# A separate program copy, with its own schedule, for the first two of sixteen sequences

## The edit

The first iteration of the loop (sequences 0 and 1) is written out ahead of the loop, with tables that say per pair which squares, scales, rounds, spreads, roots and loads it does. The first norm batch has pairs 0 and 1 and the test features, the second pairs 2 and 3, the third pairs 4 and 5; later batches have six pairs as before. Six squares are done before the pairs, the other ten that make up the lead of 16 in pairs 0 to 7. The loads, label DMAs and small DMAs of the start have another order. The test features' rest moves, for sequence 0, from GpSimd to VectorE. The work on the previous sequence's maps is left out of sequence 0, where there is none. The diff, cut to its core:

```diff
--- before.py
+++ after.py
@@ -38,6 +38,18 @@
+FIRST = [(0, 2), (2, 4), (4, 6)]
+BATCHES = len(FIRST) - 1
+SQUARES = {0: (6, 7, 8), 1: (9, 10, 11)} | {q: (8 + 2 * q, 9 + 2 * q) for q in range(2, 8)}
+LOADS = {0: (9, 10, 11), 1: (12, 13), 2: (14, 15), 3: (16, 17), 4: (18,)} | {q: (2 * q + 9, 2 * q + 10) for q in range(5, 11)}
+SPREADS = {0: (), 1: (4, 5), 2: (), 3: (), 4: (6, 7, 8)}
+SCALES = {0: (2,), 1: (3,), 2: (4,), 3: (5,), 4: (6, 7)}
+ROUNDS = {0: (), 1: (2,), 2: (3,), 3: (4,), 4: (5,), 5: (6, 7)}
+NORMS = {0: None, 1: 1, 4: 2}
+ROOTS = {0: 2, 2: 3, 5: 4}
+KEEPS = {1: 2, 3: 3, 6: 4}
...
@@ -203,6 +215,19 @@
             for s in range(TWO):
                 yield s, s // NMEM, s % NMEM // U, s % U
+        def ahead(table, by, n2, s):
+            return [n2 * TWO + k for k in table.get(s, (s + by,))] if isinstance(n2, int) else [n2 * TWO + (s + by)]
+        def early(table, n2, s):
+            return isinstance(n2, int) and s <= max(table)
+        def sequences_of(eng, body):
+            body(0)
+            with eng.Fori(1, NSEQ // 2) as n2:
+                body(n2)
         def either(eng, sequences):
             eng.wait_ge(hot_ready, 1)
...
@@ SyncE: the queue before the pairs @@
+                sp.sem_inc(done, 2 * many)
+            sp.dma_start(te_raw, te_v[0]).then_inc(te_in, 16)
+            load(0, 0, 0)
+            load(1, 1, 0)
             sp.dma_start(tempc[:, :], temp.rearrange("(o t) -> o t", o=1).broadcast_to((P, 1))).then_inc(const_in, 16)
-            sp.dma_start(te_raw, te_v[0]).then_inc(te_in, 16)
-            sp.dma_start(up[:, :, :], c_up.rearrange("p (k y) -> p k y", k=3)).then_inc(const_in, 16)
-            sp.dma_start(ways[:, :, :].rearrange("p k x -> p (k x)"), c_along.broadcast_to((WL, 5 * GX * UPS))).then_inc(const_in, 16)
-            for q in range(U):
-                load(q, q, 0)
             labels_of(lab_first, 0)
-            for q in range(U, RAW - 2):
-                load(q, q, 0)
-            sp.wait_ge(lab_sum, 1)
-            for q in range(RAW - 2, RAW):
-                load(q, q, 0)
+            load(2, 2, 0)
+            load(3, 3, 0)
+            keep_roots(0, 0, 0, U + 1)
+            kept(1)
+            spread_test(0)
+            spread(0, 0)
+            spread(1, 0)
             keep_labels(0, 0)
-            keep_roots(0, 0, 7)
+            load(4, 4, 0)
+            load(5, 5, 0)
             sp.wait_ge(labd_out, 32)
             for q in range(LABELS):
                 spread_labels(q, 0)
-            sp.wait_ge(rk_out, 64)
-            spread_test(0)
-            for q in range(SPREAD):
-                spread(q, 0)
-
-            with sp.Fori(0, NSEQ // 2) as n2:
+            keep_roots(1, 0, *FIRST[1])
+            load(6, 6, 0)
+            kept(2)
+            spread(2, 0)
+            spread(3, 0)
+            load(7, 7, 0)
+            load(8, 8, 0)
+            sp.dma_start(up[:, :, :], c_up.rearrange("p (k y) -> p k y", k=3)).then_inc(tables_in, 16)
+            sp.dma_start(ways[:, :, :].rearrange("p k x -> p (k x)"), c_along.broadcast_to((WL, 5 * GX * UPS))).then_inc(tables_in, 16)
+
...
@@ ScalarE @@
             square_test(0)
-            for q in range(SQUARE):
+            for q in range(4):
                 square(q, q, 1)
             round_test(0, 0)
-            for q in range(ROUND):
-                round_up(q, q)
+            round_up(0, 0)
+            for q in range(4, U):
+                square(q, q, 1)
+            round_up(1, 1)
 
...
+                        if early(SQUARES, n2, s):
+                            squares = [(k, k, k // RAW + 1) for k in SQUARES[s]]
+                        else:
+                            squares = [(q + SQUARE, s + SQUARE, n2 * (TWO // RAW) + ((s + SQUARE) // RAW + 1))]
+                        rounds = [(k, k) for k in ROUNDS[s]] if early(ROUNDS, n2, s) else [(q + ROUND, s + ROUND)]
+                        square(*squares[0])
                         exps(q, s, par, 1, guarded)
+                        if len(rounds) > 1:
+                            round_up(*rounds[0])
+                        if len(squares) > 1:
+                            square(*squares[1])
                         exps(q, s, par, 2, guarded)
-                        round_up(q + ROUND, s + ROUND)
+                        if rounds:
+                            round_up(*rounds[-1])
                         exps(q, s, par, 3, guarded)
+                        if len(squares) > 2:
+                            square(*squares[2])
...
@@ GpSimd @@
             add_test(0)
-            for q in range(SQUARE):
+            for q in range(4):
                 add(q, q)
-            for q in range(SCALE):
+            for q in range(2):
                 scale(q, q, 1)
-            rest_test(0, 0)
-            with pool.Fori(0, NSEQ // 2) as n2:
+            for q in range(4, U):
+                add(q, q)
...
+                    if early(SQUARES, n2, s):
+                        if s == 4:
+                            scale(6, 6, 2)
+                        for k in SQUARES[s]:
+                            add(k, k)
+                    else:
+                        add(q + SQUARE, s + SQUARE, n2 * (TWO // U))
+                    if early(SCALES, n2, s):
+                        k = SCALES[s][-1]
+                        scale(k, k, k // RK + 1)
+                    else:
+                        scale(q + SCALE, s + SCALE, n2 * (TWO // RK) + ((s + SCALE) // RK + 1))
...
@@ VectorE @@
-            dve.wait_ge(const_in, 48)
+            dve.wait_ge(const_in, 16)
             dve.tensor_scalar(hot[:, :], tempc[0:1, :], tempc[0:1, 0:1], LIMIT * LIMIT, ALU.mult, ALU.is_gt).then_inc(hot_ready, 1)
+            for step in range(RSQ):
+                inverse_root(0, step)
             add_labels(lab_first, 0)
             for step in range(RSQ):
-                inverse_root(0, step)
+                inverse_root(1, step)
             for k in range(2 * CC):
                 scale_test(0, k // 2, k % 2)
-            for q in range(ROUND):
+            dve.wait_ge(te_rounded, 1)
+            dve.tensor_tensor(te_lo[:, 0:CC * PIX], te_sc.rearrange("p c k -> p (c k)"), te_hi[:, 0:CC * PIX].bitcast(F32),
+                              ALU.subtract).then_inc(te_ready, 1)
+            for q in range(2):
                 take_rest(q, q)
-            for step in range(RSQ):
-                inverse_root(1, step)
             dve.wait_ge(inited, 12)
...
-                            if t == 2:
-                                take_rest(q + ROUND, s + ROUND)
-                            if u >= 3 and (u - 3) * JT + t < RSQ:
-                                inverse_root(n2 * (TWO // U) + (s // U + 2), (u - 3) * JT + t)
-                        if i == 0 and u == 1:
+                            if t == 1 and len(rests) > 1:
+                                take_rest(*rests[0])
+                            if t == 2 and rests:
+                                take_rest(*rests[-1])
+                            if not early(ROOTS, n2, s) and u >= 3 and (u - 3) * JT + t < RSQ:
+                                inverse_root(n2 * (TWO // U) + (s // U + (2 + BATCHES)), (u - 3) * JT + t)
+                        if early(ROOTS, n2, s) and s in ROOTS:
+                            for step in range(RSQ):
+                                inverse_root(ROOTS[s], step)
+                        if i == 0 and u == 1 and not first:
                             finish(n, 1 - par)
...
@@ TensorE @@
+            def norm_first(batch, test):
+                row, end = FIRST[batch]
+                pe.wait_ge(added, end)
+                if test:
+                    pe.wait_ge(te_added, 1)
+                if batch:
+                    pe.wait_ge(root, batch * RSQ)
+                rows = [*range(row, end), *([U] if test else [])]
+                for r in rows:
+                    for g in range(4):
+                        at = slice(g * JP, (g + 1) * JP)
+                        mm = pe.matmul(n_bank[32 * g:32 * g + 32, 0:JP], first7[:, :] if r == 0 else hots[:, 31 - r:63 - r],
+                                       te_ss[:, at] if r == U else sumsq[:, r, at], start=(r == row), stop=(r == rows[-1]))
+                mm.then_inc(normed, 1)
...
-            pe.wait_ge(const_in, 48)
+            pe.sem_inc(lined, 2)
             pe.wait_ge(inited, 9)
-            norm(0, 0, 0)
-            norm(1, U, None)
-            with pe.Fori(0, NSEQ // 2) as n2:
+            norm_first(0, True)
+            norm_first(1, False)
+            def pairs(n2):
                 for s, par, i, u in slots():
                     q, n = n2 * TWO + s, n2 * 2 + par
                     if i == 0 and u == 0:
                         pe.wait_ge(te_ready, n + 1)
                     for t in range(JT):
                         scores(q, s, par, t)
-                    if u == 2:
+                        if isinstance(n2, int) and s == 0 and t == 1:
```

(175 more changed lines are left out.)

1 line of the change is left out of this document (removed).

## What the kernel has to compute

```python
tr = transpose(train_feats).reshape(nseq, c, nmem * p2)        # c = 256, p2 = 22*22 = 484
te = transpose(test_feat).reshape(nseq, c, p2)
tr = tr / sqrt(einsum('bij,bij->bj', tr, tr))[:, None, :]
te = te / sqrt(einsum('bij,bij->bj', te, te))[:, None, :]
sim = einsum('bij,bik->bjk', te, tr)
sim = sim.reshape(nseq, p2, nmem, p2).transpose(2, 0, 1, 3)
p = softmax(softmax_temp * sim, axis=3)
pmt_down = einsum('mnij,mnj->mni', p, bilinear(train_labels, (22, 22)).reshape(nmem, nseq, p2))
pmt = bilinear(pmt_down.reshape(nmem, nseq, 22, 22), (88, 88))
mean, std = pmt.mean(axis=0), pmt.std(axis=0, ddof=1)
out = exp(20 / (1 + std ** 2) - 20) * mean + x
```

## Baseline

| what | value |
|---|---|
| time, median of 3 runs | 2769.84 us (2768.72 to 2771.37) |
| profiled execution: time, its span | 2770.78 us, 2769.0 us |
| TensorE busy | 2684.9 us (97%) |
| VectorE, ScalarE, GpSimd busy | 2470.3 (89%), 2104.3 (76%), 1963.1 us (71%) |
| stretch 20 to 40 us: TensorE busy, DMA share | 4.44 us, 0.83 |
| stretch 60 to 80 us: TensorE, VectorE busy | 20.00, 17.59 us |
| stretch 432 to 519 us: TensorE, VectorE busy | 86.29, 78.72 of 87 us |
| first norm batch's matmuls start | 18.74 us |
| first inverse root starts | 21.85 us |

### Its profile

One profiled execution on the slowest core, in us unless ns is written; L12 is line 12 of the kernel. 1 busy time (PEld: TensorE's weight loads), 2 busy tenths in 40 slices (PEclk: granted clock), 3 DMA queues, 4 the chain that ended last, 5 costly groups with the idle time before them and its releaser, 6 DMA issues.

```text
span 2769.0 us, 59766 instructions
## 1 busy us (share of the span) xinstructions
PE 2684.9 (97%) x15694; PEld 2204.8 (80%) x15694; DVE 2470.3 (89%) x5463; ACT 2104.3 (76%) x4887; POOL 1963.1 (71%) x1216
## 2 busy tenths in 40 slices
PE   3999999999999999999999999999999999999996
PEld 2888888888888888888888888888888888888885
DVE  3998998999989998899989989899899998999896
ACT  4777777777777777777777777777777777777775
POOL 5676766767677676776767667676776767777675
PEclk9999999999999999999999999999999999999998
DMA  6766667676666766677666676766667676776764
GB/s 224 195 187 195 176 181 211 181 196 178 187 184 179 194 183 198 177 202 196 188 190 180 185 203 182 197 178 188 181 180 193 187 196 177 198 201 186 194 178 129
DMA packets 245972, 520.08 MB, mean 188 GB/s; under 512 B 40808, under 2 KB 175696, under 8 KB 245561
## 3 DMA queue, kind: packets, MB, share of 16 engines
q1 hardware_dynamic: 245561, 515.55, 66.9%
HBM read 511.93 MB, written 3.51 MB: 186 GB/s over the span
## 4 chain that ended last, share of the span: by engine, by line
PE 85%; issue 6%; DVE 4%; POOL 2%; DMA 1%; ACT 1%; DVEq 0%; SPq 0%; POOLq 0%; ACTq 0%
PE banks L730 81%; PE banks L714 4%; DVE te_both L592 2%; POOL tsc_all L464 1%; DVE junk L611 1%; ACT hi_all L370 1%; DMA labd<-lab_down 1%; DMA raw_all<-L_conv_train_labels 0%; DVE lo_all L585 0%; PE banks L740 0%; DVE banks L576 0%; DMA rkb<-rkd 0%; DVE num L611 0%; ACT banks L382 0%; DVEq L609 0%
## 5 line engine op out<-in xcount | busy, mean ns | idle before, releaser
L382 ACT ACTIVATE banks<-banks 121x484 f32<-121x484 f32 x1920 | 1078.8, 562 | 577.0 <-PE banks L730 573.4
L730 PE MATMUL banks<-hi_all,te_hi 128*121 128x484 f32 x3840 | 1478.3, 385 | 34.9 <-POOL te_lo L474 22.5
L730 PE MATMUL banks<-lo_all,te_hi 128*121 128x484 f32 x3840 | 1471.5, 383 | 0.0
L611 DVE CUSTOM_DVE_ANT_0 junk<-banks,labb 121x484 bf16<-121x484 f32 x1920 | 1231.0, 654 | 180.1 <-ACT banks L382 142.1
L458 POOL TENSOR_TENSOR sumsq<-sq_all 128x484 f32<-128x484 f32 x496 | 627.3, 1265 | 759.4 <-ACT sq_all L363 736.2
L730 PE MATMUL banks<-hi_all,te_lo 128*121 128x484 f32 x3840 | 1152.1, 381 | 0.0
L464 POOL TENSOR_TENSOR tsc_all<-raw_all,rkb 128x968 f32<-128x968 f32 x483 | 1141.9, 2364 | 10.1 <-DMA rkb<-rkd 10.1
L585 DVE TENSOR_TENSOR lo_all<-tsc_all,hi_all 128x968 fp32r<-128x968 f32 x482 | 861.6, 1788 | 57.7 <-ACT hi_all L370 53.4
L730 PEld LDWEIGHTS banks<-hi_all,te_hi 128*121 128x121 f32 x3840 | 700.6, 182 | 199.4 <-issue 44.7
L730 PEld LDWEIGHTS banks<-hi_all,te_lo 128*121 128x121 f32 x3840 | 700.9, 183 | 144.6
L730 PEld LDWEIGHTS banks<-lo_all,te_hi 128*121 128x121 f32 x3840 | 701.0, 183 | 139.1
(11 more groups left out here) (52 smaller groups left out, 557.3 us busy)
## 6 DMA issues: line engine op xcount, KB each, us to landing
raw_all<-L_conv_train_feats SPq DMA_DIRECT2D x500, 484.0 KB, 7.5
rkb<-rkd SPq DMA_DIRECT2D x484, 242.0 KB, 7.4
labb<-labd SPq DMA_DIRECT2D x482, 228.8 KB
te_both<-L_conv_test_feat SPq DMA_DIRECT2D x17, 484.0 KB, 8.3
te_both<-L_conv_train_labels SPq DMA_DIRECT2D x32, 226.9 KB, 9.5
te_rkb<-rkd SPq DMA_DIRECT2D x17, 242.0 KB, 8.0
rkd<-rk_rows SPq DMA_DIRECT2D x256, 2.8 KB
one<-quotd SPq DMA_DIRECT2D x68, 58.6 KB
```

Source lines behind the costliest of these rows:

```text
L382: act.activation(bank, bank, ACT.Exp, accum_out=column(den, par, s, t)).then_inc(exped, 1)
L611: dve.tensor_tensor_reduce(out=junk[t][:, :], in0=s_bank[(s * JT + t) % BANKS], in1=labb[s % LAB][:, :], scale=1.0, scalar=0.0, op0=ALU.mu ...
L730: mm = pe.matmul(s_bank[(s * JT + t) % BANKS], te_part(te, par, c, t), part[s % PART][:, c, :], start=(k == 0), stop=(k == 5))
```

## A guess before measuring

The prediction took TensorE to be never without work for long from about 53 us, so the end moves by the start's gain less first-pair waits: 2769.8 - 19 + 10 - 1 = 2760 us, 8 times in 10 between 2751 and 2768.

## On the chip

The kernel needs nearly the same time, 0.47% more.

The changed kernel takes 2783.03 us, median of 6 runs (2780.12 to 2785.55), against 2769.89 us (2768.72 to 2771.37) before: a ratio of 1.0047, 95% interval 1.0034 to 1.006. It is slower, by 13.1 us; the forecast was 2760 us.

A forecast was written before the change was run, and what follows sets the result against it.

The forecast's parts named there:

- the price of the first pairs: TensorE, pairs 1 to 5: some 7.6 us from pair to pair instead of 5.3; 10 us lost in all.
- the path to the other side: VectorE's two extra inverse roots, late roots holding broadcasts for pairs 6 to 8 behind new loads: 2782 us; slower, chance 0.06.
- The inverse root in one piece: VectorE, nearly full: two extra inverse roots, each in one piece; in the slower case, 8 us each of three costs.
- The earlier start: Start of the kernel: first batch needs only two squares, so first score near 34 us instead of 53.23, 19 us earlier.
- the wait for a norm and the roots: Norm waiting for pair 1's square, VectorE roots after pairs 0 and 2: partly hidden in five steps' 11 us; 10 taken.
- The map work left out of sequence 0: Sequence 0: leaving out the map work gives back about 1 us.

## Afterwards

### Why the prediction was wrong

**The main cause.** The forecast was a gain of 10 us; the kernel lost 13.1. The changed kernel is slower because in pair 6 the one DMA queue waits for inverse roots (of pairs 12 to 17) ahead of the loads of pairs 21 and 22. The queue stood from 74.3 to 97.4 us; ScalarE stood 13.59 us for the load of pair 21, whose square comes in its program ahead of the rounding of pair 8; and TensorE stood 11.06 us before pair 8. With that wait moved to pair 8 and nothing else changed, the kernel took 2770.82 us instead of 2783.03, within 0.1% of the kernel before: 12.2 of the 13.1 us. That explains the loss against the kernel before. That no gain of 10 us was left even then has a second cause, the price of the first pairs.

**The first step that failed: the path to the other side.** The forecast's sum had no term for the queue. Its rival named late roots, but holding the broadcasts for pairs 6 to 8 behind new loads. It was the reverse: the loads stood behind the root wait, because SyncE takes its instructions in order. I read the root tables only for when roots are needed, and never wrote down what comes behind each wait in the queue. That the rival's time, 2782 us, lies near the measured one is luck: it was three times 8 us on top of 2760 us (which makes 2784), an assumed price with another mechanism. The inverse root in one piece, which it also named, is followed behind pair 5 by a wait of TensorE of 0.83 us, and that wait stays in the kernel that took 2770.82 us.

**The earlier start was right, its size too small.** The forecast put the first score near 34 us, 19 us early; it came at 29.67 us, 23.6 us early. With fewer squares and loads ahead of the first roots, that part worked as argued; the roots were ready at 14.4 us, where the forecast had 17.5.

**The second step that failed: the price of the first pairs was too low.** The forecast took 10 us lost in pairs 1 to 5, at 7.6 us from pair to pair instead of 5.3, with the wait for a norm and the roots hidden partly in that. Pairs 1 to 6 started at 38.45, 50.87, 61.06, 72.42, 83.06 and 88.95 us, so a pair took up to 12.4 us. From the first score to pair 6 it was 59.3 us, where the kernel before needs 35.5: 23.8 us lost instead of 10, and the whole gain of the start was gone. This term alone turns the forecast gain into none: 2769.8 - 19 + 23.8 - 1 = 2773.6 us. Together, 4.6 us more gained at the start, 13.8 us more lost in the first pairs and the 12.2 us of the queue make 21.4 of the 23.0 us between forecast and measurement.

Of the 23.8 us, by TensorE's timeline, 14.1 us are gaps (4.41, 3.83, 3.40, 0.31, 1.77 and 0.38 us), some 5 us half rate in the scores of pairs 2 to 4, and some 3.7 us norm matmuls that now stand between the scores. Three prices were wrong or missing. First, the wait for the norm of pairs 6 to 11 did not hide: TensorE stood 4.41 us for the add of pair 11, and the norm behind the gap took 2.6 us, where one of the same size at full rate took 1.4. Second, the rest (the subtraction on VectorE that leaves what the rounding cut off) took 2.99, 3.01 and 3.03 us for pairs 3 to 5, where I had put its mean of 1.79. For pair 3 it ran from 58.01 to 61.00 us while GpSimd's scale ran from 57.77 to 59.99 us; it took 1.17 us where it had no scale beside it (with rounding and rest taken two pairs ahead, at 61.74 us). Third, TensorE starts at half rate after a gap. The kernel after, TensorE's timeline at pair 3:

```profile
62.02 0.61 PE L846 MATMUL banks<-hi_all,te_hi 128*121 128x484 f32 x1
62.42 0.61 PE L846 MATMUL banks<-lo_all,te_hi 128*121 128x484 f32 x1
...
67.99 0.38 PE L846 MATMUL banks<-hi_all,te_hi 128*121 128x484 f32 x1
68.21 0.38 PE L846 MATMUL banks<-lo_all,te_hi 128*121 128x484 f32 x1
```

Starts are 0.40 us apart, then 0.22. Two tiles of pair 3 took 5.0 us (61.06 to 66.06) instead of 2.66 (half of 5.31), so behind the gap of 3.83 us some 2.3 us more were lost. The windows show it as the granted clock (stretch, its length, then busy us and count of TensorE, its weight loads, VectorE, ScalarE, GpSimd; then granted clock, DMA share, GB/s), the kernel after:

```profile
60.00:80.00 20.00, 15.23 (x56) 11.83 (x60) 12.15 (x30) 9.83 (x21) 9.54 (x7) 0.76 0.62 180
...
100.00:150.00 50.00, 38.94 (x214) 31.67 (x214) 36.69 (x77) 35.12 (x80) 31.94 (x18) 0.86 0.72 205
```

Before, both stretches had a granted clock of 1.00. The Trainium skill, "TensorE: Matmul & The Clock Gate", section "Part 1: The HAM clock gate", says that the default state is throttled and activity releases it; by that rule a start with gaps pays twice, for the gap and for the slow matmuls behind it, and the trace agrees (0.40 us between starts at 1.2 GHz, 0.22 us at 2.4 GHz).

**Why removing one bound gave nothing.** The forecast held that the norm's wait and the roots would hide in the rounding's short lead. With the rounding and rest two pairs ahead from the start, instead of one, the scores of pairs 0 to 4 were done near 70 us (before that edit pair 4 began at 72.42), but TensorE then stood 11.03 us before the norm of pairs 12 to 17, and the kernel took 2784.69 us. With the later root wait and that two-pair lead, and the adds for that norm moved ahead of GpSimd's scale, it stood 7.19 us there, for squares whose loads were queued behind another root wait. With the later root wait and the norm of pairs 6 to 11 moved behind pair 2, pair 2 started 3.3 us earlier, which was gone by pair 3. So each edit moved the wait to the next place. As I read it, three bounds (rounding, norm, roots with their DRAM trip) lie close together, since ten squares and adds of catch-up work and two further root batches go through the same in-order engines; no run shows all three lifted at once. The best of these kernels, 2769.1 us (ratio 0.9996, 0.9987 to 1.0006), only equals the kernel before: it starts its scores 22.4 us earlier (30.84 us) and is at the norm behind pair 8 at 104.44 us instead of 104.58. What a schedule with the loads of pairs 16 and 17 ahead of the root wait as well would give wasn't tried.

**What was no cause.** The program's second copy alone, with the old order, took 2769.0 us. The map work left out of sequence 0 I put at 1 us; it can't be told from the rest in these runs: from the norm behind pair 8 to the end the kernel before takes 2664.4 us, its copy with that work 2663.0, and the six kernels without it 2662.0 to 2662.8.

### What to carry to other kernels

In an in-order queue, list for each wait everything that stands behind it, and who needs that first: a wait for a result that is not needed for pairs yet can hold back loads that are needed now. An early start is worth only what the busiest engine keeps until it runs without gaps; compare the time at which a marked piece of later work (here the norm behind pair 8) starts, not the first matmul. When a start is spread over the first tiles of work, price the operations as they will run there (beside the other engines, at half rate), not at the mean of the steady state.

### What the runs showed of the hardware

- A VectorE subtraction with two inputs in the on-chip memory took 1.17 us alone and up to 3.12 us beside a GpSimd scale. The one from 58.01 us on ended 1.01 us after the scale did, and those from 69.36, 79.98 and 90.12 us on 1.02 to 1.03 us after theirs, as if each waited for the scale's end and then ran nearly in full. It goes the other way too: a GpSimd add begun at 46.51 us, during such a subtraction (45.04 to 47.17 us), took 1.72 us instead of 1.2 and ended 1.06 us after it. The timelines of VectorE, then of GpSimd, the kernel after:

```profile
58.01 2.99 DVE L674 TENSOR_TENSOR lo_all<-tsc_all,hi_all 128x968 fp32r<-128x968 f32 x1 [0.22 <-ACT hi_all L427]
```

```profile
57.77 2.22 POOL L538 TENSOR_TENSOR tsc_all<-raw_all,rkb 128x968 f32<-128x968 f32 x1
```

  The Trainium skill, "SBUF — State Buffer", section "SBUF: two separate sides", says that the two engines have one pair of ports in common, held for a whole instruction; this trace agrees.
- Gaps of 1.77 us (before pair 5) and less were followed by matmuls at full pace in the changed kernel; the gaps of 3.83 and 11.06 us were followed by two tiles or more at 0.40 us between starts, that of 3.40 us by full pace for a few matmuls and then half pace. In the kernel whose norm came behind pair 2, a gap of 3.35 us was followed by full pace at first, and one of 1.77 us by half pace. How long a gap may be isn't settled by these runs. The granted clock of a stretch doesn't show every slow piece: from 20 to 40 us of the changed kernel the windows have 1.00, though the first two tiles, from 29.67 us on, had 0.40 us between starts.
- The extra program (a second copy of two sequences on five engines, for both forms of the exponentials) had no measurable cost (2769.0 us against 2769.69 us).
